# A fused Mamba, attention and expert layer on one core: the next batch's first projections moved into the preceding turn, the shared expert moved to another PSUM bank, and loops written out as straight code

### Which function is being tuned?

```python
x = layernorm(x + mamba(x))                 # 512 inner channels, 16 states, 4-tap causal convolution
x = layernorm(x + xattn(x, ctx, ctx))       # one head; its own two layer norms and a 1024-wide ReLU block
x = layernorm(x + ffn(x))                   # 160 experts, 8 for each token, and one shared expert

def mamba(x):
    x_in, z = split(x @ in_proj_w.T)
    u = silu(causal_conv(x_in) + conv_b)
    dt, B, C = split(u @ x_proj_w.T)
    delta = softplus(dt @ dt_proj_w.T + dt_proj_b)
    h[t] = h[t-1] * exp(delta[t] * A) + delta[t] * u[t] * B[t]      # a scan over the tokens
    y = (sum_n h * C + u * D) * silu(z)
    return y @ out_proj_w.T

def ffn(x):
    top_w, top_idx = top_k(sigmoid(x @ router_w.T + bias), 8)       # weights normalised, times 2.5
    routed = sum over the chosen e of w_e * (silu(x @ gate_e.T) @ down_e.T)
    return routed + silu(x @ gate_s.T) @ down_s.T
```

### What does the change do?

On TensorE, `in_proj` of the first two channel halves and the first convolution of a batch go from tiles 0, 1 and 2 of the turn before the batch's own to tiles 13, 14 and 15 of the turn before that. The rest of the batch's projections moves up by one to three tiles, K and V by two and one, and the ScalarE and VectorE work that belongs to them moves along. The shared expert uses bank `QA` in place of `PB`, so the waits that guard the two banks change. All front turns, now from -2, and all expert turns are written out as straight code; expert turns from 16 on are nested under tests of the last filled turn.

```diff
@@ all engines of the front part but SP @@
-            for s in range(-1, 3):
-                turn(s, s % 2)
-            with eng.Fori(1, 3) as i:
-                for k in range(2):
-                    turn(i * 2 + (k + 1), 1 - k)
-            for s in range(7, NB + 3):
-                turn(s, s % 2)
+        FIRST_TURN = -2
+            for s_ in range(FIRST_TURN, NB + 3):
+                turn(s_, s_ % 2)
@@ tensor: in_proj, f == 0 @@
-                    if proj_c.at(b - 1, 8, True):
-                        pe.wait_ge(proj_c.sem, proj_c.at(b - 1, 8))
                     if v_c.at(b - 2, 1, True):
                         pe.wait_ge(v_c.sem, v_c.at(b - 2, 1))
-                    if acc_d.at(b - 4, 1, True):
-                        pe.wait_ge(acc_d.sem, acc_d.at(b - 4, 1))
+                    elif proj_c.at(b - 1, 8, True):
+                        pe.wait_ge(proj_c.sem, proj_c.at(b - 1, 8))
@@ tensor: out_proj @@
-                if mg_c.at(b - 1, 1, True):
+                if acc_d.at(b - 2, 1, True):
+                    pe.wait_ge(acc_d.sem, acc_d.at(b - 2, 1))
+                elif mg_c.at(b - 1, 1, True):
                     pe.wait_ge(mg_c.sem, mg_c.at(b - 1, 1))
@@ tensor: shared (shared_out and the readers on ACT and DVE likewise) @@
-                if exists(b + 2):
-                    pe.wait_ge(v_c.sem, v_c.at(b + 2, 1))
+                if exists(b + 1):
+                    pe.wait_ge(mg_c.sem, mg_c.at(b + 1, 1))
-                    ins = mm(PB[:, 0:T], ws_g[:, k, :], fT[:, k, :], start=k == 0, stop=k == KD - 1)
+                    ins = mm(QA[:, 0:T], ws_g[:, k, :], fT[:, k, :], start=k == 0, stop=k == KD - 1)
@@ tensor: turn @@
                     if exists(s + 1):
-                        if t < 2:
-                            in_proj(s + 1, t)
-                        elif t in (2, 3):
-                            conv_(s + 1, t - 2)
-                        elif t in (4, 5):
-                            in_proj(s + 1, t - 2)
-                        elif t == 8:
+                        if t == 0:
+                            conv_(s + 1, 1)
+                        elif t == 1:
+                            in_proj(s + 1, 2)
+                        elif t == 3:
+                            in_proj(s + 1, 3)
+                        elif t == 5:
                             x_proj(s + 1, 1 - p)
-                        elif t in (9, 10):
-                            dt_proj(s + 1, t - 9)
+                        elif t in (6, 7):
+                            dt_proj(s + 1, t - 6)
+                    if exists(s + 2):
+                        if t in (13, 14):
+                            in_proj(s + 2, t - 13)
+                        elif t == 15:
+                            conv_(s + 2, 0)
...
-                        if t == 11:
+                        if t == 9:
                             k_(s)
-                        elif t == 12:
+                        elif t == 11:
                             v_(s)
@@ vector: turn (scalar: x_in at 13, 14, conv_out(0) at 15 of the turn before, the rest earlier likewise) @@
-                    if exists(s) and t == 13:
+                    if exists(s) and t == 12:
                         v_(s)
-                        if t == 12:
+                        if t == 11:
                             softplus(s + 1, 1 - p)
                             softplus_max(s + 1, 1 - p)
-                        elif t == 13:
+                        elif t == 12:
                             delta(s + 1, 1 - p)
                             delta_u(s + 1, 1 - p)
@@ expert part: further_turns, now for all engines; further_pairs is gone @@
-            with eng.Fori(1, SURE) as i:
+            def where_filled(i):
+                if i < TURNS:
+                    with eng.If(last >= i):
+                        body(i)
+                        where_filled(i + 1)
+
+            for i in range(1, SURE):
                 body(i)
-            with eng.Fori(SURE // 4, TURNS // 4) as four:
-                with eng.If(last >= four * 4):
-                    with eng.Fori(0, 4) as k:
-                        with eng.If(last >= four * 4 + k):
-                            body(four * 4 + k)
+            where_filled(SURE)
```

More of the change, by code:

```diff
@@ L282, in tile_at @@
             return s, p, t
-        def all_turns(eng, turn):
-            for s in range(-1, 3):
-                turn(s, s % 2)
-            with eng.Fori(1, 3) as i:
-                for k in range(2):
-                    turn(i * 2 + (k + 1), 1 - k)
-            for s in range(7, NB + 3):
-                turn(s, s % 2)
+        FIRST_TURN = -2
         block = front.enter_context(nc.Block())
@@ L364, in turn @@
                     bc_out(s + 1)
+                if exists(s + 2) and s > -2:
+                    x_load(s + 2)
                 if exists(s):
                     residual_load(s, p)
-                if exists(s + 2):
-                    x_load(s + 2)
                 if exists(s + 1):
@@ L373, in turn @@
                     acc_store(s - 2)
-            for s in range(-1, NB + 3):
-                turn(s, s % 2)
+            for s_ in range(FIRST_TURN, NB + 3):
+                turn(s_, s_ % 2)
             sp.wait_ge(acc_st.sem, acc_st.at(NB - 1, 16))
@@ L509, in turn @@
                             settle(s - 3)
-            all_turns(pool, turn)
+            for s_ in range(FIRST_TURN, NB + 3):
+                turn(s_, s_ % 2)
             pool.wait_ge(scat.sem, scat.at(NB - 1, 16 * QT * TOPK))
@@ L636, in shared @@
                 act.wait_ge(ranked.sem, ranked.at(b, 1))
-                s.activation(hth, PB[:, 0:T], ACT.Tanh, scale=0.5).then_inc(sh_c.sem, 1)
-                s.activation(hs[:, :], PB[:, 0:T], ACT.Copy, scale=0.5).then_inc(sh_c.sem, 1)
+                s.activation(hth, QA[:, 0:T], ACT.Tanh, scale=0.5).then_inc(sh_c.sem, 1)
+                s.activation(hs[:, :], QA[:, 0:T], ACT.Copy, scale=0.5).then_inc(sh_c.sem, 1)
             def router(b):
@@ L671, in turn @@
                         if t == 0:
-                            x_in(s + 1, 0)
-                        elif t == 1:
-                            x_in(s + 1, 1)
+                            conv_out(s + 1, 1 - p, 1)
                         elif t in (2, 3):
-                            conv_out(s + 1, 1 - p, t - 2)
-                        elif t in (4, 5):
-                            z_in(s + 1, 1 - p, t - 4)
-                        elif t == 7:
+                            z_in(s + 1, 1 - p, t - 2)
+                        elif t == 4:
                             gates(s + 1, 1 - p)
-                        elif t == 8:
+                        elif t == 5:
                             x_proj(s + 1, 1 - p)
-                        elif t in (9, 10):
-                            dt_proj(s + 1, 1 - p, t - 9)
+                        elif t in (6, 7):
+                            dt_proj(s + 1, 1 - p, t - 6)
+                    if exists(s + 2):
+                        if t in (13, 14):
+                            x_in(s + 2, t - 13)
+                        elif t == 15:
+                            conv_out(s + 2, p, 0)
                     if exists(s - 1):
@@ L705, in turn @@
                             copy_out(s - 1, aT_f, QA, aT, aT_c)
-                    if exists(s) and t == 11:
+                    if exists(s) and t == 10:
                         k_(s)
@@ L718, in turn @@
                     if exists(s + 1):
-                        if t == 10:
+                        if t == 9:
                             softplus(s + 1, 1 - p)
-                        elif t == 11:
+                        elif t == 10:
                             softplus_ln(s + 1, 1 - p)
-            all_turns(act, turn)
+            for s_ in range(FIRST_TURN, NB + 3):
+                turn(s_, s_ % 2)
         @block.tensor
@@ L849, in k_ @@
                 else:
-                    pe.wait_ge(acc_d.sem, acc_d.at(b - 3, 1))
+                    pe.wait_ge(v_c.sem, v_c.at(b - 1, 1))
                 for i in range(KD):
@@ L910, in shared_out @@
                 for q in range(QT):
-                    ins = mm(pair(PB)[:, q, :], hs[:, q * P:(q + 1) * P], ws_d[:, :], start=True, stop=True)
+                    ins = mm(pair(QA)[:, q, :], hs[:, q * P:(q + 1) * P], ws_d[:, :], start=True, stop=True)
                 ins.then_inc(so_f.sem, 1)
@@ L938, in turn @@
                     if exists(s + 1):
-                        if t < 2:
-                            in_proj(s + 1, t)
-                        elif t in (2, 3):
-                            conv_(s + 1, t - 2)
-                        elif t in (4, 5):
-                            in_proj(s + 1, t - 2)
-                        elif t == 8:
-                            x_proj(s + 1, 1 - p)
-                        elif t in (9, 10):
-                            dt_proj(s + 1, t - 9)
+                        if t == 0:
[4 more added lines that the diff above has]
```

(47 more changed lines are left out.)

### Where does the old version spend its time?

How to read it: one execution, slowest core, us unless ns; L and a number is a source line. 1 busy time by engine, 2 the same in 40 slices (tenths; PEclk the granted TensorE clock), 3 DMA queues, 4 the chain that set the end, 5 groups by cost and what they waited for, 6 DMA issues and landing times. The chain is left out here.

```text
span 1457.8 us, 19977 instructions
## 1 busy us (share of the span) xinstructions
PE 1047.9 (72%) x4882; PEld 856.9 (59%) x4882; DVE 854.5 (59%) x1428; ACT 632.7 (43%) x1548; POOL 766.8 (53%) x684
## 2 busy tenths in 40 slices
PE   5587979789689579589587755208777777787656
PEld 3465758668568468478476644106566666565544
DVE  0588896886886876887897632233333333333246
ACT  3574756636537537537544221003343343343300
POOL 0354664557756746756758464414555555555500
PEclk9598999899799789799789887558999998989879
DMA  5374747220320310320310111137676666765377
GB/s 182 131 224 130 224 130 223 98 89 37 100 88 30 128 60 28 122 70 33 122 62 35 47 48 51 62 101 212 200 226 187 198 206 180 218 201 178 112 294 282
DMA packets 118416, 194.92 MB, mean 134 GB/s; under 512 B 17685, under 2 KB 83379, under 8 KB 115923
## 3 DMA queue, kind: packets, MB, share of 16 engines
q1 hardware_dynamic: 79890, 134.54, 29.9%
q0 software_dynamic: 16512, 35.19, 6.6%
q10 hardware_dynamic: 21952, 24.51, 5.4%
HBM read 155.21 MB, written 75.64 MB: 158 GB/s over the span
## 5 line engine op out<-in xcount | busy, mean ns | idle before, releaser
L411 POOL TENSOR_TENSOR inf<-bc,du 128x1024 f32<-128x1024 f32 x128 | 301.3, 2356 | 188.8 <-DVEq L1020 115.2
L786 PE MATMUL Y<-hb,ident 128*128 128x256 f32 x1024 | 272.8, 415 | 83.3 <-DVE u L1038 78.9
L1022 DVE TENSOR_TENSOR_SCAN DA<-DA,inf 128x1024 f32<-128x1024 f32 x128 | 293.5, 2293 | 49.1 <-ACT DA L593 44.3
L1400 POOL DMA_INDIRECT yp_dram<-ys,pid x216 | 210.4, 974 | 212.4 <-ACT ys L1473 107.1
L786 PEld LDWEIGHTS Y<-hb,ident 128*128 128x128 f32 x1024 | 211.0, 209 | 124.0 <-issue 48.5
L593 ACT ACTIVATE DA<-dl,a_neg 128x255 f32<-128x255 f32 x512 | 213.0, 466 | 0.2
L1440 PE MATMUL DA<-wt,h 128*128 128x256 f32 x432 | 146.8, 425 | 55.1 <-ACT h L1466 42.6
L1433 PE MATMUL DA<-xgT,wt 128*128 128x128 f32 x864 | 152.5, 304 | 46.5 <-issue 28.0
L465 POOL DMA_INDIRECT xe_dram<-x2e,ad_i x128 | 130.9, 1023 | 62.4 <-issue 36.0
L1029 DVE TENSOR_TENSOR hb<-DA,bc 128x1024 f32<-128x1024 f32 x128 | 156.4, 1222 | 10.8 <-DVE DA L1022 1.0
L1433 PEld LDWEIGHTS DA<-xgT,wt 128*128 128x128 f32 x864 | 127.2, 211 | 60.3 <-issue 35.8
(11 more groups left out here) (259 smaller groups left out, 1554.4 us busy)
## 6 DMA issues: line engine op xcount, KB each, us to landing
wt<-in_w_moe SPq DMA_DIRECT2D x216, 256.0 KB
bc<-bc_dram SPq DMA_DIRECT2D x32, 1024.0 KB, 5.5
xg_all<-xe_dram SPq DMA_DIRECT2D x216, 140.0 KB
Y<-yp_dram SPq DMA_DIRECT2D x16, 1024.0 KB, 6.2
xe_dram<-zeros ACTq DMA_DIRECT2D x2, 7420.0 KB, 24.1
xe_dram<-zeros ACTq DMA_DIRECT2D x1, 7560.0 KB, 25.2
yp_dram<-ys,pid POOLq DMA_INDIRECT x216
xt<-in_xT SPq DMA_DIRECT2D x8, 256.0 KB, 3.9
```

The costliest lines, as they stand in the source:

```text
L411: g.tensor_tensor(inf[t % NI][:, :, :], bc[gr][:, 0, :, :], du[p][:, c, :].unsqueeze(1).to_broadcast([P, SG, T]), ALU.mult).then_inc(inflo ...
L786: ins = mm(Y[:, 0:T], ident[:, :], hb[t % NH][:, n, :], start=gr == 0 and n == 0, stop=gr == NG - 1 and n == SG - 1, skip_group_check=True)
L1022: v.tensor_tensor_scan(da[:, :], da[:, :], inf[t % NI][:, :, :].rearrange("p n t -> p (n t)"), 0.0, ALU.mult, ALU.add).then_inc(scan_d.sem, 1)
L1400: g.indirect_dma_start(yp_dram, bass.IndirectOffsetOnAxis(ap=pid[:, half * UNROLL + s_:half * UNROLL + s_ + 1], axis=0), ys[s_][:, :], Non ...
```

### How fast was the old version?

| | us |
|---|---|
| time before, median of 3 (1452.49 to 1457.11) | 1455.71 |
| profiled execution, its time | 1459.56 |
| profiled execution, its span | 1457.8 |
| busy in the span: PE / DVE / POOL / ACT | 1047.9 / 854.5 / 766.8 / 632.7 |
| busy in 525 to 600 us of the span: PE / DVE | 67.13 / 54.85 of 75 |
| busy in 825 to 975 us: PE / DVE | 59.11 / 47.28 of 150 |
| busy in 1050 to 1125 us: PE / DVE / POOL, DMA share | 58.23 / 26.13 / 40.64 of 75, 0.69 |

### Faster or slower?

Run time went down by 2.6%.

| | us |
|---|---|
| after, median of 4 runs (1415.12 to 1421.43) | 1420.4 |
| before, median of 4 runs (1452.49 to 1458.95) | 1456.41 |
| ratio, with its 95% interval | 0.9739 (0.9712 to 0.9767) |
| span of the profiled execution, before and after | 1457.8, 1413.4 |

The kernel became 36 us faster; 80 us were forecast, and the measured time lies inside the stated range (1320 to 1436 us), at its slow end, with less than half of the forecast gain.

The account below looks back on a forecast made before the run. No engine is busy all turn: TensorE bounds the first half, VectorE the last tiles, where TensorE has idle time. Gains of 52 + 6 + 22 = 80 us give 1376 us, range 1320 to 1436 us.

Parts of the forecast that it names:

- 52 for moved projections: Front turns: two in_proj and one convolution, 7.4 us, moved into idle tiles 13 to 15 would save 52 us.
- 6 for the loop over front turns written out: Loop over turns 3 to 6: its two rounds' starts show 2.91 us of nothing; straight code saves about 6 us.
- 22 for straight expert code: Expert part, 27 turns: straight code saves 22 us of TensorE's 40.5 us unexplained waits, part being covered by later transfers.
- 6.5 us in each of 8 turns: Front part: nearly all of the 7.4 us moved out of a turn's first half is gained, 52 us in all.
- two starts of 2.91 us: Loop over turns 3 to 6: each of two rounds starts with 2.91 us of nothing shown, about 6 us saved.
- The 40.5 us: Expert part: TensorE's 28.0 + 12.5 us of waits for nothing shown, taken for loop jumps, about 1.5 us per turn.
- The rival that the forecast named: Expert part: refetching straight code adds 79 us; V wait cuts front gain to 50; about 1485 us; chance of slower 0.09.

### Why was the prediction wrong in size, though right in direction?

The kernel got 36 us faster (1456.4 to 1420.4 us), and 80 us were forecast: 52 for moved projections, 6 for the loop over front turns written out, 22 for straight expert code. The main cause of the outcome is the front part, which gave about 15 us in place of 58: the changed kernel with only its expert loops put back took 1439.2 us against 1454.7 us for the kernel before. The moved projections shortened only the four full turns, by 4.3 us each, or 17 us, instead of eight turns by 6.5 us, and part of the front part's gain did not reach the total. The straight expert code, worth 19 us, gave the larger part.

**The step that failed: 6.5 us in each of 8 turns.** Both factors were too large.

- The count. Only turns 3 to 6 have every stage of the pipeline at work; turn 7 has no next batch, so nothing could be moved out of it. In turns 3 to 6 a turn fell from 104.8 us (with the front loops written out and nothing moved) to 100.5 us. Turns 0, 1 and 2 together took 243.6 us before and 241.6 us after, but 245.0 us in another kernel with the same front code, so no gain is shown there. In turns 0 and 1 TensorE had idle time in tiles 0 to 10 (busy 36.8 of 44.0 us and 45.9 of 50.1 us before). In turn 2 it was full and stayed so (59.7 of 61.9 us before, 60.4 of 61.2 us after), as the convolution moved out of it began 1.0 us before the turn and ran into it. From the start of turn 7 to the last `acc` it was 192.3 us before and 191.2 us after. The first scan even began 2.3 us later: ScalarE now has the next batch's copies ahead of it, and VectorE's wait before that scan grew from 3.42 to 6.97 us. The forecast had read one full turn and multiplied by the number of batches.
- The size. In tiles 0 to 10, where TensorE was busy 62.66 of 64.39 us, the forecast held: 6.3 us of its work went and the stretch became 5.7 us shorter. In tiles 11 to 15 the forecast took TensorE's idle time for free room, but these tiles do not follow TensorE, and the change made them longer, 41.8 in place of 40.7 us, for the reason that follows.

**What holds the last tiles.** It is not the wait that looks worst. TensorE waited 8.84 us for V ahead of the moved `in_proj`; with V taken one tile sooner the wait was gone, the turn stayed at 100.5 us and the time at 1420.3 us. Nor is it the router, which now stands behind the second moved `in_proj`. VectorE waits for it 0.6 to 3.1 us in a full turn, and next does `hs`, a product of two SBUF tiles for the shared expert. VectorE's timeline in turn 5 of the changed kernel, where that wait is longest:

```profile
595.08 0.49 DVE L1096 TENSOR_TENSOR key<-QF,b_r 128x320 f32<-128x320 f32 x1 [3.05 <-PE QF L891]
596.65 0.67 DVE L1101 SCALAR_TENSOR_TENSOR hs<-cum,hs 128x256 f32<-128x256 f32 x1 [1.08 <-ACT hs L631]
597.25 2.29 DVE L1023 TENSOR_TENSOR_SCAN DA<-DA,inf 128x1024 f32<-128x1024 f32 x1
```

GpSimd's timeline in the same turn, the start of the sequence that ends with an affine step (L436), and that end:

```profile
584.48 0.23 POOL L409 TENSOR_SCALAR ve<-mv 128x2 f32<-128x2 f32 x1 [4.71 <-DVE mv L1051]
...
593.45 2.36 POOL L403 TENSOR_TENSOR inf<-bc,du 128x1024 f32<-128x1024 f32 x1
595.76 1.27 POOL L436 TENSOR_TENSOR x2a<-x2a,rows 128x512 f32<-128x512 f32 x1
```

With the router put first, VectorE's 3.05 us wait went in this turn, but `hs` took 3.66 in place of 0.67 us, and the scan of tile 15 came no sooner. The same shows in turns 3 to 6 of all kernels whose `hs` is in tile 14, those before the change included: `hs` lasts between 0.49 and 3.66 us, but it always ends 0.28 to 0.31 us after that affine step, and the scan stands right behind it. So GpSimd's sequence, by holding `hs`, sets when tile 15 begins, and the wait for the router only fills time in which `hs` would be held. The sequence starts when VectorE has the statistics (`mv`) of tile 12's norm. With the front loops written out and nothing moved, that start comes 20.0 us after the scan of tile 11, and the scan of tile 15 follows 13.6 us later; in the changed kernel it is 21.8 and 12.8 us, which gives the 1 us by which the last tiles grew. On VectorE, V and delta, which the change moved from tile 13 to 12, now stand ahead of that norm, and the softplus, moved from tile 12 to 11, ahead of the norm before it. This is read from the traces; no run put that work back.

With the router first and `hs` moved behind the next scan as well, that scan came 3.7 us sooner, tile 15 grew by about 2 us, and a full turn took 98.8 us. So some 1.7 of the 2.2 us that were missing in a turn (6.5 less 4.3) lay in the wait and the instruction held by GpSimd together. In two of these four turns `hs` was held again, and they took 99.4 us against 98.2 and 98.4 us; what else holds the rest was not tried.

**The loop over front turns, forecast 6 us.** It was read as two starts of 2.91 us, but such a gap shows once in VectorE's timeline, ahead of turn 5. Written out alone the loop made turns 3 to 6 shorter by 8.2 us in the trace, near the forecast but not by its reading: turn 4, which ends with the gap, gave 3.0 us, and the other three 5.2 us. The whole kernel went only from 1454.7 to 1452.1 us, ratio 0.9978 (0.9950 to 1.0005), which does not decide whether the 8.2 us reach the total.

**The expert part, forecast 22 us.** The size was near: with the expert loops put back the changed kernel took 1439.2 us, so straight code there gives 19 us; a turn of eight blocks takes 13.8 in place of 14.6 us, by the starts of VectorE's `pid` (L1582) from the second turn to the last. The reading behind it was wrong, so that the size came out was luck. The 40.5 us in which TensorE waited for nothing that the profile shows were taken for jumps, but as straight code it waits 53.5 us under the same heading, and with the changed front part and the loops of before it waits 27.7 us. The headings shift among each other: TensorE's wait for ScalarE's `h` is 62.3 us with the loops and 18.3 us without, and GpSimd's wait for ScalarE's `ys` falls from 137.0 to 98.1 us while its wait for nothing shown rises from 61.8 to 86.5 us. What the traces show is that every engine does nearly the same work in 16.7 us less; whether jumps, the registers that straight code does without, or one engine above the others cost the time was not isolated.

**The rival that the forecast named,** straight code that stalls because it is fetched anew, did not come. The instruction queues moved 1.20 in place of 0.67 MB, and the expert part became shorter. The Trainium skill, page Runtime: NRT & Kernel Launch, section Instruction fetch mechanics, says that code is fetched ahead in order, mostly hidden, and that a taken branch out of the pages at hand has to wait for a fetch. The trace agrees in sign: straight code is 19 us faster over 27 turns; a single fetch is not seen in it.

**The two sums.** The forecast's terms, read from the traces, are 17.5 us for the moves (turns 3 to 6, 419.4 to 401.9 us), 8.2 for the front loop (427.6 to 419.4) and 18.5 for the expert part (404.8 to 386.3), together 44.2 us, and the spans differ by as much (1457.8 and 1413.4 us), as the smaller differences elsewhere cancel. The medians differ by 36 us, because the profiled execution of the kernel before was a long one (1459.6 us, above each of the four runs) and that of the changed kernel the shortest (1415.1 us). The two terms of the front part come to 25.7 us in the traces but to 15 us in the medians. VectorE's longer wait ahead of the first scan takes 3.6 us of that; the rest is not assigned, and the start varies by more: two kernels with the same front code began turn 3 at 302.9 and 309.3 us.

### What carries over to other kernels?

Idle time of one engine in a stretch that another engine paces is not free room: work that moves there, or moves along with it on other engines, can delay what the pacing sequence starts with. An instruction that ends at the same place however early it starts shows what paces the stretch; here `hs` did, and taking away the wait ahead of it only made it longer. Count a per-turn gain only for the turns in which the engine that is relieved is full, by the starts of one repeated instruction from turn to turn, and not by the number of batches. And the longest wait in a list need not be on the path: here removing one of 8.84 us left the time as it was, as the same engine then waited elsewhere.

### What did the runs show of the hardware?

- A VectorE instruction with two inputs in SBUF can be held for the whole of GpSimd's instructions: the same 128x256 product took 0.41, 0.67 and 3.66 us, the last while two GpSimd instructions of 2.36 and 1.27 us followed each other. The scans, with one input in PSUM, stayed between 2.28 and 2.30 us in all 128 cases of the kernel before. The Trainium skill, page SBUF — State Buffer, section Who interferes with whom, says that VectorE's second SBUF input comes through a read port shared with GpSimd and that the later one waits for the whole instruction. The trace agrees, with one addition: the hold can outlast one instruction. In the 3.66 us case VectorE got through only after the second, while the 0.41 us case began 0.07 us before a GpSimd instruction ended and got in ahead of the next. In both it got in between two affine steps, where GpSimd's records leave a gap of 0.08 us; between the product and the first affine step they leave none.
- The start varies between runs of the same code: the second `in_proj` of the first batch took 1.99 us in the changed kernel and 3.74 us in the one that differs from it only in the expert part, and the first scan began at 61.29 and 64.32 us. The profile gives a granted clock of 1.00 for 10 to 20 us in both. What decides it was not tried.
